# Two attention pieces instead of one after each of the first feed-forward groups

## The chip, the cores and the metric

The kernel runs on one Trainium2 chip, on 8 cores, each of which computes one of eight sequences by itself; no data passes between cores. The metric is the device time in microseconds of the slowest core.

## What is computed

One post-norm layer on x of shape 8 x 4096 x 1024 (f32): a linear attention with a decayed 64 x 64 state, then a gated feed-forward with int8-like weights, each followed by a layer norm.

```python
q = einsum('btd,sd->bts', x, Wq) + bq      # k, v alike, DS = 64
d = sigmoid(decay)
def step(S, qkv_t):                         # over t = 0..4095
    S = d[None, :, None] * S + v_t[:, :, None] * k_t[:, None, :]
    return S, einsum('bij,bj->bi', S, q_t)
attn = x + einsum('bts,ds->btd', scan_out, Wo) + bo
x = layernorm(x + attn)
wg, wu, wd = w_gate / 127, w_up / 127, w_down / 127        # HIDDEN = 3072
h = silu(x @ wg.T) * (x @ wu.T)
x = layernorm(x + h @ wd.T)
```

## The kernel before

A core walks its 4096 tokens in eight chunks of 512 tokens (`NCH` = 8). Activations are split into a bf16 high part and a bf16 low part (`x1Th`, `x1Tl`, `hTh`, `hTl`), and TensorE multiplies both with bf16 weights. The weights come as int32 and are converted once by DMAs on GpSimd's queue into bf16 scratch in HBM (`wg_s`, `wu_s`, `wd_s`); SyncE's queue loads them from there, double-buffered.

**The program order is written by hand.** A small class `Prog` collects operations; each engine then executes its own in the order in which they were added, with semaphore waits for the operations named in `deps`. VectorE, ScalarE and GpSimd also wait for their own previous operation before each one, and GpSimd's DMAs are part of that chain: its next operation waits until the DMA before it has landed.

**`ffn(c, thunks)`** is the feed-forward of chunk c. Its first part runs over 24 groups `hc` of 128 hidden units. A group has 16 gate matmuls (L617, into the first bank of `PS[hc % 2]`), 16 up matmuls (L633, the second bank), and then silu on ScalarE into `sg` (L643), the product on VectorE into `htmp` (L650, called hmul here), the high part on ScalarE into `hTh` (L658), and the low part on GpSimd into `hTl` (L665). A gate matmul waits for the silu, an up matmul for the hmul, of two groups earlier. hmul waits for the previous group's low part. Its second part, `down_pass`, multiplies by `wd` (L723) in two halves of the output columns, with `down_evac` (L743) and the layer norm `ln_tail` (L755 to L786) behind.

**The attention of chunk c + 1 is woven into `ffn(c)`.** `stage_attn(n)` returns a list of thunks, small functions that add operations. The first fifteen are, in order:

- `t_q`, `t_k` (L301, 24 matmuls each, into the two banks of `PS[2]`; evictions L313 and L322 on VectorE), called q and k here
- `t_v(0)`, `t_v(2)` (L334, L341, into `PS[3]`; the eviction L348 belongs to the second), v0 and v2
- `t_sc` (scores, L358, eviction L365), `t_kt` (transposes of k, L375, which need the evictions of k and v; eviction L381), sc and kt
- four `t_scan(s)`, scan0 to scan3: three pairs of matmuls, L392, L400, L407; L400 reads the state that the scan before wrote. VectorE then forms the new state in two operations, L414 into `tsum` and L421 into `stt2`
- `t_ao`: no matmuls; four rounds of a product on VectorE (L433), a high part on ScalarE into `aoTh` (L438), a low part on VectorE into `aoTl` (L442)
- `t_proj(0)` (L464, 6 matmuls that read `aoTh` and `aoTl`; residual on VectorE, L477, called res), `t_ln1(0)` (L497 to L523: VectorE and one square root on ScalarE), `t_proj(1)`, `t_ln1(1)`; here proj0, ln1_0, proj1, ln1_1

The other twelve (`t_proj(2)` and on, then the transposes `t_x1` and `t_xt`) are called in the first half of `down_pass` by `pump_late`. `pump(k)` calls the next k of the fifteen and does nothing once they are used up. So after the matmuls and evictions of group `hc` the kernel before calls thunk number `hc`, for `hc` 0 to 14, and TensorE meets the thunk's matmuls between two groups. The attention of chunk 0 runs alone, ahead of `ffn(0)`, all thunks one after the other (the prologue). `ffn(7)` has no thunks.

Of the kernel before, what the change touches and what calls it, by code (L numbers as in the profile page):

```python
# [106 lines left out]
def build(T_core):  # L107
# [23 lines left out]
    with es:  # L131
# [444 lines left out]
        def ffn(c, thunks):  # L576
# [4 lines left out]
            def pump(k=1):  # L581
                for _ in range(k):
                    if tq:
                        tq.pop(0)()
# [10 lines left out]
            for hc in range(NH):  # L595
# [43 lines left out]
                if hc % 2 == 1:  # L639
# [18 lines left out]
                             lambda e, hc=hc: e.copy(  # L658
                                 hTh[:, hc * CHUNK:(hc + 1) * CHUNK],
                                 htmp[:, 0:CHUNK]),  # L660
# [4 lines left out]
                            lambda e, hc=hc: e.tensor_tensor(  # L665
                                hTl[:, hc * CHUNK:(hc + 1) * CHUNK],
                                htmp[:, 0:CHUNK],
                                hTh[:, hc * CHUNK:(hc + 1) * CHUNK],
                                ALU.subtract),
# [1 line left out]
                prev_hmul[spar] = o_h  # L671
                prev_hh[1] = o_h
                hlo_by[hc] = o_h
                pump(1)

            down_by_hc = {}
            res2h = {}
# [225 lines left out]
        for c in range(NCH):  # L903
            thunks = stage_attn(c + 1) if c + 1 < NCH else []
            ffn(c, thunks)
# [62 lines left out]
```

How the kernel before makes its waits and increments, by code:

```python
            def body(eng):  # L72
                waited = {}
                prev = None
                def wait_for(d):
                    sk, v = d["sem_key"], d["cum"]
                    if waited.get(sk, -1) >= v:
                        return
                    eng.wait_ge(sems[sk], v)
                    waited[sk] = v
                for op in self.ops:
                    if op["eng"] != eng_name:
                        continue
                    for d in op["deps"]:
                        if d["eng"] == eng_name and not d["dma"] and not chain:
                            continue
                        wait_for(d)
                    if chain and prev is not None:
                        wait_for(prev)
                    if op["prewait"] is not None:
                        wait_for(op["prewait"])
                    if chain:
                        prev = op
                    instr = op["fn"](eng)
                    if op["need_inc"]:
                        instr.then_inc(sems[op["sem_key"]],
                                       16 if op["dma"] else 1)
```

## Time and profile before

| | us |
|---|---|
| median of three runs | 2522.63 |
| lowest, highest | 2481.6, 2645.06 |
| the profiled execution, its own time | 2482.14 |
| its span on the slowest core (core 7) | 2480.1 |
| spans of the eight cores | 2463.8 to 2480.1 |
| mean granted TensorE clock | 0.973 to 0.974 on all cores |

The span is the time from a core's first to its last instruction; what lies around it is 2 us. Times in a timeline count from the span's start. TensorE's matmul records are pipelined and overlap (a record of 0.38 us, the next one 0.216 later), so the pace is read from their starts. The granted clock is a share of full speed.

### The profile page before, as it was taken

What the parts mean: (1) busy time and instruction counts of PE and PEld (TensorE: products, weight loads), DVE (VectorE), ACT (ScalarE), POOL (GpSimd) and SP (SyncE); (2) the same over time, 40 slices, a digit from 0 to 9 for tenths busy, and PEclk for the clock granted to TensorE, in tenths of its full rate; (3) what the DMA queues carried; (4) which work ended last, traced back from release to release, by engine and by line L of the source; (5) the groups of instructions that cost most, each with busy time, mean ns of one, the idle gap of its engine ahead of it and who ended that gap; (6) DMA issues with size and microseconds to landing.
All of it is one profiled execution on the core that took longest, in us unless ns stands there. A gap on an engine that the chain in (4) does not pass through costs nothing.

```text
span 2480.1 us, 30677 instructions; the slowest of 8 cores (2463.8 to 2480.1 us)
## 1 busy us (share of the span) xinstructions
PE 2287.6 (92%) x11429; PEld 1082.5 (44%) x11429; DVE 538.0 (22%) x1082; ACT 382.7 (15%) x595; POOL 255.7 (10%) x244
## 2 busy tenths in 40 slices
PE   2662999999999999999999999999999999989996
PEld 1331445444444445444444444444454444434442
DVE  2400113212122123032132122121231221221102
ACT  1100122012110122012210121111220122001100
POOL 0000110011100111011100111011100111001100
PEclk9686999999999999999999999999999999999998
DMA  6896222322133222222223221231213221232212
GB/s 139 121 127 110 69 77 75 105 85 69 47 96 113 68 69 81 86 98 69 67 85 112 68 68 64 90 119 67 79 34 95 86 68 60 60 119 81 81 47 81
DMA packets 62390, 206.79 MB, mean 83 GB/s; under 512 B 7123, under 2 KB 7123, under 8 KB 60644
## 3 DMA queue, kind: packets, MB, share of 16 engines
q1 hardware_dynamic: 55748, 152.07, 19.4%
q0 software_dynamic: 6496, 52.76, 9.7%
q8 instruction: 93, 1.52, 0.2%
q14 instruction: 53, 0.43, 0.1%
HBM read 206.90 MB, written 35.65 MB: 98 GB/s over the span
## 4 chain that ended last, share of the span: by engine, by line
PE 84%; DMA 9%; DVE 3%; another core or an unknown queue 2%; issue 1%; ACT 1%; DVEq 0%; POOL 0%; ACTq 0%; SPq 0%; POOLq 0%
PE pb L617 25%; PE pb L633 25%; PE pb L723 25%; PE pb L301 3%; DMA wu_s<-wuT 3%; DMA wg_s<-wgT 2%; DMA wd<-wd_s 2%; PE pb L464 1%; PE pb L536 1%; PE pb L334 1%; DMA xA<-x 1%; PE pb L268 1%; DVE aoTl L442 1%; DVE htmp L650 0%
## 5 line engine op out<-in xcount | busy, mean ns | idle before, releaser
L633 PE MATMUL pb<-x1Th,wu 128*128 128x512 bf16 x1536 | 583.1, 380 | 67.2 <-DVE htmp L650 67.2
L723 PE MATMUL pb<-wd,hTh 128*128 128x512 bf16 x1528 | 580.0, 380 | 20.1 <-DMA wd<-wd_s 9.8
L617 PE MATMUL pb<-x1Th,wg 128*128 128x512 bf16 x1536 | 584.1, 380 | 6.5 <-ACT sg L643 5.5
L617 PE MATMUL pb<-x1Tl,wg 128*128 128x512 bf16 x1536 | 583.1, 380 | 0.0
L633 PE MATMUL pb<-x1Tl,wu 128*128 128x512 bf16 x1536 | 583.0, 380 | 0.0
L723 PE MATMUL pb<-wd,hTl 128*128 128x512 bf16 x1528 | 580.0, 380 | 0.0
L650 DVE SCALAR_TENSOR_TENSOR htmp<-pb,sg 128x512 f32<-128x512 f32 x192 | 132.7, 691 | 1124.6 <-PE pb L633 988.6
L665 POOL TENSOR_TENSOR hTl<-htmp,hTh 128x512 bf16<-128x512 f32 x192 | 229.3, 1194 | 1129.8 <-ACT hTh L658 1096.5
L633 PEld LDWEIGHTS pb<-x1Th,wu 128*128 128x128 bf16 x1536 | 150.5, 98 | 249.4 <-issue 68.7
L723 PEld LDWEIGHTS pb<-wd,hTh 128*128 128x128 bf16 x1528 | 149.5, 98 | 205.1 <-issue 35.1
L658 ACT CAST hTh<-htmp 128x512 bf16<-128x512 f32 x192 | 118.6, 618 | 747.8 <-DVE htmp L650 747.8
L617 PEld LDWEIGHTS pb<-x1Th,wg 128*128 128x128 bf16 x1536 | 150.3, 98 | 190.7 <-issue 14.3
L633 PEld LDWEIGHTS pb<-x1Tl,wu 128*128 128x128 bf16 x1536 | 150.5, 98 | 181.6 <-issue 0.8
L617 PEld LDWEIGHTS pb<-x1Tl,wg 128*128 128x128 bf16 x1536 | 150.6, 98 | 173.4 <-issue 1.1
L723 PEld LDWEIGHTS pb<-wd,hTl 128*128 128x128 bf16 x1528 | 149.6, 98 | 171.5 <-issue 0.8
L643 ACT ACTIVATE sg<-pb 128x512 f32<-128x512 f32 x192 | 114.6, 597 | 379.8 <-PE pb L617 371.3
L743 DVE SCALAR_TENSOR_TENSOR x<-pb,x 128x512 f32<-128x512 f32 x64 | 44.3, 692 | 495.7 <-PE pb L723 455.0
L193 POOL DMA_DIRECT2D out<-x x30 | 16.1, 536 | 825.5 <-DVE stats L760 690.7
L777 ACT ACTIVATE stats<-stats 128x1 f32<-128x1 f32 x32 | 6.5, 203 | 572.2 <-DVE stats L772 572.2
L279 DVE SCALAR_TENSOR_TENSOR xTl<-pb,xTh 128x1024 bf16<-128x1024 f32 x32 | 39.2, 1224 | 42.6 <-ACT xTh L274 42.5
L547 DVE SCALAR_TENSOR_TENSOR x1Tl<-pb,x1Th 128x1024 bf16<-128x1024 f32 x32 | 39.2, 1224 | 42.5 <-ACT x1Th L542 41.8
L274 ACT CAST xTh<-pb 128x1024 bf16<-128x1024 f32 x32 | 32.4, 1012 | 83.1 <-PE pb L268 83.1
(127 smaller groups left out, 1102.5 us busy)
## 6 DMA issues: line engine op xcount, KB each, us to landing
wg<-wg_s SPq DMA_DIRECT2D x96, 512.0 KB, 3.3
wu<-wu_s SPq DMA_DIRECT2D x96, 512.0 KB, 3.4
wd<-wd_s SPq DMA_DIRECT2D x192, 256.0 KB, 2.6
out<-x POOLq DMA_DIRECT2D x30, 512.0 KB, 3.0
xA<-x POOLq DMA_DIRECT2D x4, 2048.0 KB, 8.9
xB<-x POOLq DMA_DIRECT2D x4, 2048.0 KB, 8.2
wd_s<-wdT POOLq DMA_DIRECT2D x1, 6144.0 KB, 55.9
wg_s<-wgT POOLq DMA_DIRECT2D x1, 4608.0 KB, 48.1
```

The lines of the kernel that those rows point to most:

```text
L274: lambda e, s=s, pi=pi: e.copy(xTh.ap().rearrange("p (dc t) -> p dc t", dc=ND)[:, :, s * 128:(s + 1) * 128], PS[pi].ap().rearrange("p (dc ...
L279: lambda e, s=s, pi=pi: e.scalar_tensor_tensor(xTl.ap().rearrange("p (dc t) -> p dc t", dc=ND)[:, :, s * 128:(s + 1) * 128], PS[pi].ap().r ...
L301: lambda e, dc=dc, wsrc=wsrc, xsrc=xsrc, psl=psl, k=k: e.matmul(psl, wsrc[:, dc * 64:(dc + 1) * 64], xsrc[:, dc * CHUNK:(dc + 1) * CHUNK], ...
L547: lambda e, s=s: e.scalar_tensor_tensor(x1Tl.ap().rearrange("p (dc t) -> p dc t", dc=ND)[:, :, s * 128:(s + 1) * 128], PS[2].ap().rearrang ...
L617: lambda e, off=off, dc=dc, xsrc=xsrc, rot=rot, xi=xi: e.matmul(PS[rot][:, 0:512], wg[:, off:off + 128], xsrc[:, dc * CHUNK:(dc + 1) * CHUNK],
L633: lambda e, off=off, dc=dc, xsrc=xsrc, rot=rot, xi=xi: e.matmul(PS[rot][:, 512:1024], wu[:, off:off + 128], xsrc[:, dc * CHUNK:(dc + 1) * ...
L643: lambda e, spar=spar, rot=rot: e.activation(sg[:, 0:CHUNK], PS[rot][:, 0:512], AF.Silu, scale=float(QSC)),
L650: lambda e, rot=rot: e.scalar_tensor_tensor(htmp[:, 0:CHUNK], PS[rot][:, 512:1024], float(QSC), sg[:, 0:CHUNK], ALU.mult, ALU.mult),
L658: lambda e, hc=hc: e.copy(hTh[:, hc * CHUNK:(hc + 1) * CHUNK], htmp[:, 0:CHUNK]),
L665: lambda e, hc=hc: e.tensor_tensor(hTl[:, hc * CHUNK:(hc + 1) * CHUNK], htmp[:, 0:CHUNK], hTh[:, hc * CHUNK:(hc + 1) * CHUNK], ALU.subtract),
L723: lambda e, hc=hc, s=s, par=par, hsrc=hsrc, xi=xi, pbase=pbase: e.matmul(PS[pbase + s // 2][:, (s % 2) * 512:(s % 2 + 1) * 512], hsrc[:, h ...
L743: lambda e, s=s, half=half, sb2=sb2, pbase=pbase: e.scalar_tensor_tensor(x1ph(c, s, half), PS[pbase + s // 2][:, (s % 2) * 512:(s % 2 + 1) ...
```

## The change

After each of the first twelve groups, two thunks are called instead of one:

```diff
@@ -671,7 +671,7 @@
                 prev_hmul[spar] = o_h
                 prev_hh[1] = o_h
                 hlo_by[hc] = o_h
-                pump(1)
+                pump(2 if hc < 12 else 1)
 
             down_by_hc = {}
             res2h = {}
```

The fifteen thunks are used up after `hc` 7. No operation is added, removed or altered, and the dependencies of each stay the same; what changes is the place of the thunks' operations in the order of TensorE, VectorE and ScalarE. The functions called:

```python
            def pump(k=1):
                for _ in range(k):
                    if tq:
                        tq.pop(0)()
```

## Rows read from the trace of the kernel before

**Rows 1.** The page, part 1: busy us, share of the span, instructions.
```profile
PE 2287.6 (92%) x11429; PEld 1082.5 (44%) x11429; DVE 538.0 (22%) x1082; ACT 382.7 (15%) x595; POOL 255.7 (10%) x244
```

**Rows 2.** TensorE's waits: who <- for whom: us in total, times, longest.
```profile
PE pb L633 <- DVE htmp L650: 67.2, 1, 67.2
...
PE pb L464 <- DVE aoTl L442: 8.8, 8, 6.0
...
PE pb L617 <- ACT sg L643: 5.5, 1, 5.5
...
PE pb L400 <- DVE stt L421: 1.4, 3, 0.6
```

**Rows 3.** Timeline of TensorE, second chunk: start, us, instruction, [idle before].
```profile
578.69 0.38 PE L617 MATMUL pb<-x1Th,wg 128*128 128x512 bf16 x1
...
585.38 0.38 PE L633 MATMUL pb<-x1Tl,wu 128*128 128x512 bf16 x1
586.11 0.38 PE L464 MATMUL pb<-woh,aoTh 65*128 65x512 bf16 x1 [0.36 <-DVE aoTl L442]
```

**Rows 4.** Timeline of VectorE, second chunk: its start, `t_ao`, after `t_ln1`.
```profile
500.98 0.69 DVE L650 SCALAR_TENSOR_TENSOR htmp<-pb,sg 128x512 f32<-128x512 f32 x1 [1.16 <-ACT sg L643]
...
579.16 0.69 DVE L650 SCALAR_TENSOR_TENSOR htmp<-pb,sg 128x512 f32<-128x512 f32 x1 [6.31 <-PE pb L633]
...
581.17 0.94 DVE L442 SCALAR_TENSOR_TENSOR aoTl<-tsum,aoTh 64x128 bf16<-64x128 f32 x1 [0.93 <-ACT aoTh L438]
...
583.12 0.28 DVE L442 SCALAR_TENSOR_TENSOR aoTl<-tsum,aoTh 64x128 bf16<-64x128 f32 x1 [0.61 <-ACT aoTh L438]
...
585.68 0.28 DVE L442 SCALAR_TENSOR_TENSOR aoTl<-tsum,aoTh 64x128 bf16<-64x128 f32 x1 [0.61 <-ACT aoTh L438]
...
601.70 0.69 DVE L650 SCALAR_TENSOR_TENSOR htmp<-pb,sg 128x512 f32<-128x512 f32 x1 [1.40 <-PE pb L633]
```

**Rows 5.** Timeline of TensorE, last chunk, behind its wait for `sg`.
```profile
2220.98 0.59 PE L617 MATMUL pb<-x1Th,wg 128*128 128x512 bf16 x1 [5.50 <-ACT sg L643]
...
2224.76 0.38 PE L617 MATMUL pb<-x1Tl,wg 128*128 128x512 bf16 x1
```

**Rows 6.** Windows: stretch, us, busy us of PE, PEld, DVE, ACT, POOL, then PEclk, DMA.
```profile
2221.00:2225.00 4.00, 4.00 (x11) 1.42 (x12) 0.69 (x1) 1.22 (x2) 1.48 (x2) 0.53 0.32 131
2226.00:2374.00 148.00, 148.00 (x688) 67.11 (x686) 14.56 (x22) 26.72 (x44) 25.38 (x22) 1.00 0.21 68
231.60:235.00 3.40, 3.33 (x9) 1.25 (x10) 1.43 (x2) 1.57 (x3) 1.15 (x1) 0.53 0.00 0
```

**Rows 7.** Timeline of TensorE, second chunk, a scan between two groups.
```profile
570.48 0.38 PE L633 MATMUL pb<-x1Tl,wu 128*128 128x512 bf16 x1
570.79 0.43 PE L392 MATMUL pb<-at,vt 128*64 128x128 f32 x2
571.15 0.43 PE L400 MATMUL pb<-qT,stt 64*64 64x128 f32 x2
571.51 0.33 PE L407 MATMUL pb<-vt,ktok 128*64 128x64 f32 x2
571.77 0.39 PE L617 MATMUL pb<-x1Th,wg 128*128 128x512 bf16 x1
```

**Rows 8.** Timeline of VectorE at the same scan.
```profile
571.52 0.69 DVE L650 SCALAR_TENSOR_TENSOR htmp<-pb,sg 128x512 f32<-128x512 f32 x1 [6.97 <-PE pb L633]
...
572.63 0.22 DVE L421 TENSOR_TENSOR stt<-tsum,rowC 64x64 f32<-64x64 f32 x1
```

**Rows 9.** Timeline of GpSimd, first chunk, at the end of the long wait.
```profile
221.86 0.54 POOL L193 DMA_DIRECT2D xA<-x  x1 [55.92 <-DMA wd_s<-wdT]
229.51 1.15 POOL L665 TENSOR_TENSOR hTl<-htmp,hTh 128x512 bf16<-128x512 f32 x1 [7.11 <-DMA xA<-x]
```

**Rows 10.** Timeline of TensorE, first chunk, v2 and the gate behind it.
```profile
236.63 0.19 PE L334 MATMUL pb<-wvh,xTh 128*128 128x64 bf16 x1
...
238.96 0.39 PE L617 MATMUL pb<-x1Th,wg 128*128 128x512 bf16 x1
```

## Prediction

> **What bounds the kernel now.** I read the page first. TensorE is busy for 92% of the span, VectorE for 22% [rows 1], so a change pays or costs only through what TensorE waits for, or through the clock it is granted. Second, TensorE's waits [rows 2]: one wait of 67.2 us, once, in the first chunk; a 5.5 us wait in the last; and small ones. The one that matters here is the wait of the projection (L464) for `aoTl` (L442): 8.8 us in eight waits of which one is 6.0, so the other seven are 0.4 each (the first one is the prologue's). Third, the timelines around one hidden group, a scan and the `t_ao` chain, in order of time.
>
> One group (gate and up of one `hc`, 32 matmuls) starts its first at 578.69 and its last at 585.38 [rows 3]: 6.69 / 31 = 0.216 us apart, 6.9 us for 32. Everything that a thunk leaves to VectorE and ScalarE has one such group as cover, because TensorE runs the next group before it reaches the next thunk. After the first chunk nothing on TensorE has an absolute time except DMA landings of a few us; each us that TensorE stalls in a chunk is therefore a us at the end.
>
> **The change.** It adds and removes no instruction; it reorders. In each of the seven calls of `ffn` that have thunks, the fifteen early ones come in pairs: (q, k), (v0, v2), (sc, kt), (scan0, scan1), (scan2, scan3), (ao, proj0), (ln1_0, proj1), ln1_1, after `hc` 0 to 7; before, one came after each of `hc` 0 to 14. `hc` 8 to 14 lose theirs. What counts in a pair is whether the second thunk's TensorE work needs the first one's VectorE result.
>
> *Step 1, (ao, proj0).* `t_ao` has no TensorE work. It starts behind that group's hmul (L650) and its hi copy on ScalarE; then four rounds of VectorE, ScalarE, VectorE follow. In the trace the previous group ends at 578.69, hmul starts at 579.16, `aoTl`'s last part starts at 585.68 and takes 0.28 [rows 4]; proj0 starts at 586.11 [rows 3]. From the end of the group to proj0 that is 586.11 - 578.69 = 7.42 us. Before, group `hc` 11 fills it up to 585.38 + 0.22 = 585.60, so 0.51 is paid. After, proj0 stands right behind the up matmuls of `hc` 5 and TensorE stands idle for all 7.42. The same neighbours (hmul, hi copy, lo subtraction on GpSimd) run beside the chain, so I take its length unchanged. The cost is 7.42 - 0.51 = 6.91 a chunk, x7 = **48.4**. Bounds: the back-to-back run in the prologue has no hmul ahead and waits 6.0 [rows 2]; that less 0.5 gives 5.5 x 7 = 38. Above, nothing in the trace is longer than 7.42.
>
> *Step 2, clock after that stall.* The one wait of about this length outside the first chunk is the 5.5 us of the last chunk [rows 2]. TensorE resumes at 2220.98, and its matmuls come 0.43 apart until 2224.76 [rows 5], at a granted clock of 0.53 (near the 1.2 GHz level), against 1.00 (2.4 GHz) afterwards [rows 6]. Nine matmuls took 3.78 where 1.94 were due, so 1.84 lost. After the 67.2 us wait the stretch 231.60 to 235.00 has 0.53 too [rows 6], 3.40 x 0.47 = 1.60 lost. I take 1.7 a stall, x7 = **11.9**. Bounds: nothing, if the clock does not fall at all, and 2 x 1.84 x 7 = 26 if it stays down twice as long.
>
> *Step 3, scan pairs.* A scan alone takes TensorE from 570.79 to 571.77, 0.98 us [rows 7]. Its state update on VectorE starts at 572.63, because tsum stands behind hmul (571.52, 0.69) in VectorE's order [rows 8]. It takes 0.22 and so ends at 572.85. The next scan's second matmul pair (L400) needs that state; with the 0.15 from VectorE's end to TensorE's start (585.96 to 586.11 at `t_ao`) it starts at 573.00, and its 0.36 and the last pair's 0.26 end at 573.62. That is 2.83 from 570.79; two scans apart cost 0.98 x 2 and one more switch into a waiting thunk, 0.09 (570.48 to 570.79 is 0.31 instead of 0.22 [rows 7]), so 2.05. The pair costs +0.78; two pairs a chunk, 14 in all, **10.9**. Bounds: 14 x 0.43 = 6, the idle time at L400 in the prologue's run (below 0.5 each: 1.4 in three), and 14 x 1.2 if hmul is late by half its length.
>
> *Step 4, pairs that don't wait.* q and k, v0 and v2 have no order between them; sc needs q and k, done a group earlier; kt needs k and v, done a group earlier too. Each such pair saves a switch of 0.09 on each side, about 0.35 a chunk, **-2.5** in all (nothing to -5).
>
> *Step 5, VectorE after the moved thunks.* `t_ln1` now comes in the same gap as proj1, so res1 (1024 columns, so by hmul's 0.69 for 512 an estimated 1.4 us) stands behind ln1_0 on VectorE, and hmul of the next group behind both. In the trace hmul at 601.70, which followed ln1, had still waited 1.40 us for TensorE with VectorE idle [rows 4]; after, a further 6 x 0.216 = 1.3 us of proj1 lies between, and who waits for that hmul is the up matmul two groups on. Nothing is paid; without this cover it would be at most 1.4 x 7 = 10. At a chunk's start hmul of `hc` 0 is late (500.98, behind the previous chunk's layer norm) [rows 4]; the second group on must wait for it. It is covered today with q and k between the groups, and after with k earlier and v besides, so it is only covered better.
>
> *Step 6, the 67.2 us wait.* It ends when GpSimd, which held back `hTl` of `hc` 0 until its queue of weight conversions and the x load had landed, gets to it at 229.51 [rows 9], after which hmul of `hc` 1 follows. That time is set by DMA and stays. Up to there TensorE did q, k, v0 and the gate of `hc` 3 before; after, it does q, k, v0, v2 and sc, and then kt waits for v's eviction, which is behind hmul of `hc` 1 on VectorE. Behind the release then come: 0.5 for that eviction, and the gate, 16 x 0.216 = 3.46, in place of v2, which took 236.63 to 238.96 = 2.33 [rows 10], and sc, eight small fp32 matmuls, at the scan's 0.36 a pair 1.4. Sum: 3.96 - 3.73 = **+0.2**; between -3.7 (if kt doesn't wait) and +2.
>
> **The sum.** 48.4 + 11.9 + 10.9 - 2.5 + 0.2 = 68.9 us. The profiled execution took 2482.14 us (span 2480.1), so 2551 us, a factor of 1.028. That execution lies 40 us under the median of the three runs shown (2522.63) and equals the fastest; if the changed kernel's runs scatter likewise, their median is 2551 + 40 = 2591.
>
> **The rivals.**
> *A, the clock does not fall, or falls for much longer.* Without step 2 the time is 2539; with twice its price 2563. The two waits above speak for one fall each of the size taken. Chance 0.12 together.
> *B, not slower: TensorE runs the gate matmuls of `hc` 6 while proj0 waits.* Then steps 1 and 2 are gone, and 3 to 6 leave 2482 + 8.6 = 2491. It decides once over 20 us of the 48 are hidden. Against it: while L633 waited 67.2 us in the first chunk [rows 2], v2's matmuls (L334), which wait for nothing, stood behind it in program order and came only at 236.63 [rows 10]. Chance 0.03.
> *C, the chain shortens.* In the first round `aoTl` takes 0.94 beside GpSimd's subtraction, in the others 0.28 [rows 4]; if the idle TensorE or a shifted GpSimd makes the rounds quicker, at the prologue's 6.0 us the sum is 59, the time 2541. Under 49.6 us (2%) it is no longer slower by what can be measured; that needs the clock's price gone as well. Chance of that 0.05.
> *D, the denser stretch draws a lower clock.* After the change `hc` 8 to 14 run without thunks, 7 x 6.9 x 7 = 338 us of matmuls that had small gaps. Against it: the last chunk, with no thunks at all, holds a granted clock of 1.00 from 2226 to 2374 [rows 6]. How far a disturbed run can go is shown by the highest run before, 2645; with the sum on top 2714. Chance 0.05.
> The Trainium skill, "TensorE: Matmul & The Clock Gate" (section "Seeing it yourself"), says that a die goes to 13/16 of the clock once three of its cores run dense matmuls, and stays there; by that rule this estimate for the 338 us would be 338 x 3/13 = 78 us more. The trace does not agree: all eight cores ran the same dense matmuls, and this one shows 1.00 [rows 6].
>
> **How the numbers follow.** My forecast, the stall with its clock fall, has 0.75. Its own range is 2535 (lower bounds of steps 1 and 3, 53.6 in all) to 2570 (upper bounds of steps 2 and 3). The predicted time is 2551. Because the measured median may stand 40 us above the undisturbed execution, as before, the range reaches to 2592 above; A, and C's upper part, lie inside it. B and the far end of D are left out. What a measurement of this kernel can tell from no change is about 2%, 50 us. Slower by more: 0.75 + A 0.12 + D 0.05 = 0.92, less 0.02 for a low outcome of A: 0.90. Within 2%: C 0.05, B 0.03 and that 0.02, less a part for luck: 0.09. Faster: 0.01.
>
> **What would show it.** Step 1: TensorE's waits hold L464 for L442 eight times with seven of about 7.1 us, 56 us in all instead of 8.8. Step 2: the granted clock is near 0.5 for 3 to 4 us after each of them, so seven new dips a core. Step 3: L400 waits for `stt` L421 14 times more, 0.5 to 0.8 each. Step 5: no new TensorE wait for hmul. Step 6: the wait in the first chunk is put to L375, near 68 us, and ends at the same time. The prediction is wrong if L464's wait stays short, or if the stretch from one chunk's first gate matmul to the next's grows by less than 7 or more than 13 us (9.8 forecast: 68.7 / 7).

## The result, and the profile after

The changed kernel takes 1.028 times as long as the one before (95% interval 1.027 to 1.030). Its profiled execution took 2550.93 us against 2482.14 before, 68.8 us more; the forecast was 2551. The median of its ten runs is 2553.1, and that of ten runs of the kernel before 2482.91, so the 40 us that the prediction allowed above the profiled execution were not needed. In some executions the cores of one die, or of both, are granted a lower clock (here down to a mean of 0.82 on a die, 2930.91 us), and the ratios in this document leave these out.

The page, part 1, of the changed kernel, answers to [rows 1]:

```profile
PE 2300.6 (90%) x11429; PEld 1089.4 (43%) x11429; DVE 538.1 (21%) x1082; ACT 382.7 (15%) x595; POOL 255.7 (10%) x244
```

The counts are the same; TensorE is busy 13 us longer, though it does the same matmuls, which already points at the clock. The other 56 us are time in which it is not busy. TensorE's waits in the changed kernel (who <- for whom: us in total, times, longest), to be read against [rows 2]:

```profile
PE pb L375 <- DVE vt L348: 66.4, 1, 66.4
PE pb L464 <- DVE aoTl L442: 57.2, 8, 7.6
...
PE pb L400 <- DVE stt L421: 10.4, 17, 0.6
...
PE pb L723 <- DVE htmp L650: 9.6, 8, 1.5
...
PE pb L617 <- ACT sg L643: 5.5, 1, 5.5
```

proj0's wait for `aoTl` has gone from 8.8 to 57.2 us, +48.4. The scans' wait for the state has fourteen new members and +9.0 us. The long wait of the first chunk is now put to kt and has kept its length. No new wait for hmul has come: the 9.6 us at L723 stand in the trace of before too.

The timeline of TensorE in the second chunk (start, us, instruction, idle before) shows what the largest of them looks like:

```profile
555.39 0.38 PE L633 MATMUL pb<-x1Tl,wu 128*128 128x512 bf16 x1
563.38 0.58 PE L464 MATMUL pb<-woh,aoTh 65*128 65x512 bf16 x1 [7.62 <-DVE aoTl L442]
...
565.90 0.63 PE L617 MATMUL pb<-x1Th,wg 128*128 128x512 bf16 x1
...
569.31 0.56 PE L617 MATMUL pb<-x1Th,wg 128*128 128x512 bf16 x1
569.71 0.38 PE L617 MATMUL pb<-x1Tl,wg 128*128 128x512 bf16 x1
```

Between the up matmuls of `hc` 5 and proj0 nothing runs. After that proj0's six matmuls and nine of the gate's go at about 0.43 us each, and only at 569.71 the pace of 0.216 returns. The windows of 10 us behind each of the seven resumptions, and as the eighth the one behind the wait for `sg` in the last chunk (columns as in [rows 6], PEclk is the last but two), give the granted clock:

```profile
266.62:276.62 10.00, 10.00 (x33) 3.93 (x34) 1.23 (x2) 0.60 (x1) 0.00 (x0) 0.70 0.01 2
563.38:573.38 10.00, 9.99 (x32) 3.84 (x33) 1.23 (x2) 0.60 (x1) 0.00 (x0) 0.69 0.01 2
860.00:870.00 10.00, 10.00 (x32) 3.89 (x33) 1.23 (x2) 0.60 (x1) 0.00 (x0) 0.67 0.00 0
1156.50:1166.50 10.00, 10.00 (x31) 3.85 (x32) 1.23 (x2) 0.60 (x1) 0.00 (x0) 0.65 0.00 0
1452.67:1462.67 10.00, 10.00 (x37) 4.11 (x38) 1.23 (x2) 0.60 (x1) 0.00 (x0) 0.78 0.01 2
1749.01:1759.01 10.00, 10.00 (x35) 4.03 (x36) 1.23 (x2) 0.60 (x1) 0.00 (x0) 0.75 0.00 0
2043.92:2053.92 10.00, 10.00 (x31) 3.74 (x32) 1.23 (x2) 0.60 (x1) 0.00 (x0) 0.64 0.00 0
2289.82:2299.82 10.00, 10.00 (x39) 4.20 (x40) 2.07 (x3) 2.46 (x5) 2.85 (x3) 0.82 0.13 53
```

10 x (1 - clock) is the time lost in each: 3.0 us on average over the seven, 1.8 in the eighth. The prediction had taken 1.7 for each of the seven. These are the waits of one core; the eight cores together are looked at with e6 and e7.

The scan pair, timeline of TensorE, answers to [rows 7]:

```profile
536.68 0.43 PE L392 MATMUL pb<-at,vt 128*64 128x128 f32 x2
537.05 0.43 PE L400 MATMUL pb<-qT,stt 64*64 64x128 f32 x2
537.40 0.33 PE L407 MATMUL pb<-vt,ktok 128*64 128x64 f32 x2
537.57 0.38 PE L392 MATMUL pb<-at,vt 128*64 128x128 f32 x2
538.59 0.40 PE L400 MATMUL pb<-qT,stt 64*64 64x128 f32 x2 [0.64 <-DVE stt L421]
538.92 0.33 PE L407 MATMUL pb<-vt,ktok 128*64 128x64 f32 x2
539.18 0.39 PE L617 MATMUL pb<-x1Th,wg 128*128 128x512 bf16 x1
```

It takes 539.18 - 536.68 = 2.50 us, where 2.83 was expected.

**One number for each part.** Behind the first chunk the stretch from a chunk's first gate matmul to its first down matmul repeats to a few tenths of a us in the kernel before; where the clock falls it varies by up to 1.5 us, hence the averages. It holds all the moved thunks, so it measures each edit more finely than the whole time does. On the profiled core of before it runs from 770.56 to 962.25 (third chunk), 191.69 us; after, from 789.25 to 991.49, 202.24. Averaged over the eight cores and the third to sixth chunk, from the starts in the timelines (e1 to e7 are the experiments below):

| kernel | us | over before |
|---|---|---|
| before | 191.69 | |
| changed | 201.99 | +10.30 |
| all pairs but (ao, proj0) (e1) | 192.15 | +0.46 |
| only (ao, proj0) (e2) | 201.42 | +9.73 |
| only the scan pairs (e3) | 192.62 | +0.93 |
| only the three free pairs (e4) | 191.29 | -0.40 |
| changed, wait filled with matmuls (e5) | 199.00 | +7.31 |
| changed, wait ahead of the gate (e6) | 201.14 | +9.45 |
| changed, short ao chain (e7) | 199.03 | +7.34 |

The edits add up: 9.73 + 0.93 - 0.40 = 10.26 for 10.30 measured. Added over all seven chunks, with +9.8 in the first and +9.6 in the last of them, the stretch grows by 70.9 us; the other stages came out about 2 us shorter, a difference whose cause stays open, and that leaves the 68.8. From one chunk's first gate matmul to the next's, which is the measure that the prediction named, the growth is 9.9 us on average over the seven chunks and eight cores, against 9.8 forecast.

### The profile page after: what moved, and what is told of

It is laid out like the page before. It is cut to its first block, busy times and chain, and to the rows that moved or that the text cites. A ratio compares the mean times of both kernels' runs of the same rounds, so it can differ in the third digit from the quotient of the medians.

```text
span 2549.1 us, 30697 instructions; the slowest of 8 cores (2531.1 to 2549.1 us)
## 1 busy us (share of the span) xinstructions
PE 2300.6 (90%) x11429; PEld 1089.4 (43%) x11429; DVE 538.1 (21%) x1082; ACT 382.7 (15%) x595; POOL 255.7 (10%) x244
## 4 chain that ended last, share of the span: by engine, by line
PE 83%; DMA 9%; DVE 3%; another core or an unknown queue 2%; issue 2%; ACT 1%; DVEq 0%; POOL 0%; ACTq 0%; SPq 0%; POOLq 0%
PE pb L617 26%; PE pb L633 25%; PE pb L723 24%; DMA wg_s<-wgT 3%; PE pb L301 2%; DMA wu_s<-wuT 2%; DMA wd<-wd_s 2%; PE pb L464 2%; PE pb L536 1%; DVE htmp L650 1%; PE pb L334 1%; DMA xA<-x 1%; PE pb L268 1%; DVE aoTl L442 1%
## 5 line engine op out<-in xcount | busy, mean ns | idle before, releaser
L617 PE MATMUL pb<-x1Th,wg 128*128 128x512 bf16 x1536 | 592.6, 386 | 6.5 <-ACT sg L643 5.5
L723 PE MATMUL pb<-wd,hTh 128*128 128x512 bf16 x1528 | 579.0, 379 | 19.5 <-DMA wd<-wd_s 9.6
L617 PE MATMUL pb<-x1Tl,wg 128*128 128x512 bf16 x1536 | 591.1, 385 | 0.0
L723 PE MATMUL pb<-wd,hTl 128*128 128x512 bf16 x1528 | 579.0, 379 | 0.0
L723 PEld LDWEIGHTS pb<-wd,hTh 128*128 128x128 bf16 x1528 | 149.3, 98 | 203.1 <-issue 32.7
L723 PEld LDWEIGHTS pb<-wd,hTl 128*128 128x128 bf16 x1528 | 149.4, 98 | 171.0
L464 PE MATMUL pb<-woh,aoTh 65*128 65x512 bf16 x64 | 29.3, 459 | 64.6 <-DVE aoTl L442 57.2
L375 PE MATMUL pb<-idn,kT 64*128 64x64 f32 x32 | 3.5, 233 | 66.4 <-DVE vt L348 66.4
```

Source lines behind the costliest of these rows:

```text
L464: lambda e, s=s, hh=hh, asrc=asrc, wsrc=wsrc, first=first, last=last: e.matmul(PS[2][:, hh * 512:(hh + 1) * 512], asrc[:, s * 128:(s + 1) ...
L617: lambda e, off=off, dc=dc, xsrc=xsrc, rot=rot, xi=xi: e.matmul(PS[rot][:, 0:512], wg[:, off:off + 128], xsrc[:, dc * CHUNK:(dc + 1) * CHUNK],
L723: lambda e, hc=hc, s=s, par=par, hsrc=hsrc, xi=xi, pbase=pbase: e.matmul(PS[pbase + s // 2][:, (s % 2) * 512:(s % 2 + 1) * 512], hsrc[:, h ...
```

## The experiments

All are compared with the kernel before on the same chip.

**Which pair it is.** Four schedules, each one line in place of the change's:

```diff
-                pump(2 if hc < 12 else 1)
+                pump(2 if hc < 5 else 1)          # e1: all pairs but (ao, proj0) and behind
+                pump(2 if hc == 10 else 1)        # e2: only (ao, proj0)
+                pump(2 if hc in (6, 7) else 1)    # e3: only the scan pairs
+                pump(2 if hc < 3 else 1)          # e4: only (q, k), (v0, v2), (sc, kt)
```

> Thunks come two at a time after groups 0 to 4 only (q,k | v0,v2 | sc,kt | scan0,scan1 | scan2,scan3), then one at a time: ao after group 5, proj0 after group 6. Theory T (the loss is the pair ao, proj0: the wait of proj0 for the ao chain, 6.9 us more in each of 7 chunks, and the clock fall behind it, about 3 us each by the profile after): almost all of the 69 us comes back, only the scan pairs stay (14 x 0.45 us, less the saved switches), so 2482 to 2488 us, ratio to before 1.000 to 1.002. Rival R (the loss comes from moving all thunks early, into the first groups, and from the groups without thunks, whatever pair they stand in): 40 us or more stay, over 2520 us.

Measured: ratio 0.9998 (0.997 to 1.002), 2481.81 us in the profiled execution. TensorE's waits:

```profile
PE pb L400 <- DVE stt L421: 10.4, 17, 0.6
...
PE pb L464 <- DVE aoTl L442: 8.9, 8, 6.0
```

The scans wait as in the changed kernel, proj0 as in the one before, and the loss is gone but for the 0.46 us a chunk of the table, 3 us in all, though ten thunks stand as early as in the changed kernel and more groups run without a thunk than before. That they were moved forward and that the groups behind are bare costs nothing.

> Only ao and proj0 come together, after group 10; every other thunk keeps one group of its own, as before (those behind proj0 move up by one group). Theory T: 7 x (6.9 + about 3) = 70 us over before, 2548 to 2555 us, ratio 1.027 to 1.029, the same as the whole change. Rival R: a small loss, under 2500 us.

Measured: ratio 1.026 (1.022 to 1.031), 2549.39 us. The wait is the changed kernel's to the tenth:

```profile
PE pb L464 <- DVE aoTl L442: 57.2, 8, 7.6
```

This one adjacency is nearly all of the loss. With e1 it is shown from both sides: taken out of the change, the loss goes; put alone into the kernel before, it comes.

> Only the scans come in pairs, after groups 6 and 7, all else one at a time. By the profile after, a pair takes 2.50 us on TensorE where two scans apart take 2.05 to 2.15: 14 x 0.35 to 0.45 = 5 to 6 us over before, ratio 1.002 to 1.0025. By the prediction on record it is 14 x 0.78 = 10.9 us, ratio 1.0044.

Measured: 1.002 (1.000 to 1.004), about 5 us; the stretch says 0.93 x 7 = 6.5. The figure from the profile after holds; the one on record, 10.9, was too high.

> Only the three pairs with no wait between them (q,k | v0,v2 | sc,kt), then one at a time. Theory: a small gain from saved switches, 0.35 us a chunk or 2.5 us, plus up to 4 us from work drawn ahead of the long wait of the first chunk: 2476 to 2482 us, ratio 0.997 to 1.000. Rival: moving them is not free (VectorE late at the chunk's start), ratio over 1.001.

Measured: 0.9974 (0.9950 to 0.9999), so a small gain, 6 us with an interval from nothing to 12. The stretch shows 0.40 x 7 = 2.8 us of it, or 3.7 when all seven chunks are added; the rest lies within the interval.

**The clock apart from the wait.** Thirty matmuls are put between ao and proj0, into a bank that is free at that time, and their result is not read:

```diff
                 st["ev_ao"] = ev
                 bankR[4] = ev
+                for k in range(30 if n > 0 else 0):
+                    p.add("tensor",
+                          lambda e: e.matmul(
+                              PS[3][:, 512:1024], wkh[:, 0:128],
+                              x1Th[:, 0:CHUNK], start=True, stop=True),
+                          deps=[bankR.get(7)] if k == 0 else [],
                          tag="fill%d_%d" % (n, k))
```

> The changed kernel, with 30 matmuls of 128x512 into a free PSUM bank between ao and proj0 in each of the 7 chunks; their results are not used, and the output is that of the kernel. They last 30 x 0.216 = 6.5 us of the 7.4 us that proj0 waits, so the wait keeps its length and TensorE is idle for under 1 us. Theory: the clock stays at 1.00, and proj0 and the gate matmuls behind it take 1.3 and 3.46 us instead of 2.5 and 5.3; 3.05 x 7 = 21 us less than the changed kernel, 2529 to 2533 us, ratio to before 1.019 to 1.021. By the price of step 2 on record (1.7 each) it is 12 us less, 2539, ratio 1.023. If the clock is not the cause of the slow matmuls: 2551.

Measured: 1.0204 (1.018 to 1.023), 2532.82 us in the profiled execution, 18 less than the changed kernel's. The window where proj0 and the gate run in the second chunk, behind the filled wait:

```profile
562.50:569.00 6.50, 6.46 (x30) 2.94 (x31) 1.23 (x2) 0.60 (x1) 0.00 (x0) 1.00 0.00 0
```

and the timeline of TensorE ahead of it:

```profile
554.76 6.64 PE L452 MATMUL pb<-x1Th,wkh 128*128 128x512 bf16 x30
562.54 0.38 PE L471 MATMUL pb<-woh,aoTh 65*128 65x512 bf16 x1 [1.14 <-DVE aoTl L442]
```

From the end of the group to proj0 that is 562.54 - 554.76 = 7.78 us, as in the changed kernel (563.38 - 555.39 - 0.22 = 7.77). So the chain ends when it did and proj0 waits as long. Yet the clock stays at 1.00 behind all seven of these waits on all eight cores, and the stretch is 201.99 - 199.00 = 2.99 us shorter. So 3.0 of the 9.7 us a chunk are the clock's and not the wait's, and the other 6.7 are the wait's 6.9, less about 0.2, an estimate for the switch that a pair saves. The engine has more matmuls to do and the kernel is faster: idle time is what the clock falls for.

**What sets how long the clock stays low.** The last chunk's wait costs 1.8 us of clock on this core and the new ones 3.0. Two things differ: the new waits are longer (7.3 us on average against 5.5), and behind them stand proj0's matmuls, with 65 rows, where the old one has the gate's, with 128. In e6 the same wait stands ahead of the gate:

```diff
                             dep = [l_g, x1T_done.get(c), bankR.get(2 * rot)]
+                            if hc == 6:
+                                dep.append(ao_box.get(c + 1))
@@
                 bankR[4] = ev
+                ao_box[n] = ev
@@
-                pump(2 if hc < 12 else 1)
+                pump(1 if hc == 5 else 2)
```

> The changed kernel, but after group 5 ao alone; the first gate matmul of group 6 waits for ao's result too, and proj0 and ln1_0 come after group 6, proj1 and ln1_1 after group 7. So the same wait of 7.4 us stands ahead of full 128-row gate matmuls and not ahead of proj0's 65-row ones. Theory a (how long the clock stays low is set by the wait's length and moment): the same loss of about 3 us behind each wait, 2548 to 2553 us. Theory b (proj0's matmuls, which use 65 of 128 rows, keep the clock low for longer): 1.5 to 1.9 us lost behind each wait as in the last chunk before the change, so 8 to 10 us less, 2540 to 2543 us.

Measured: 1.0265 (1.024 to 1.030), 2545.87 us. Its windows of 10 us behind each resumption:

```profile
265.96:275.96 10.00, 9.99 (x33) 3.87 (x34) 0.00 (x0) 0.60 (x1) 0.00 (x0) 0.70 0.01 2
564.23:574.23 10.00, 10.00 (x36) 4.04 (x37) 0.35 (x1) 0.60 (x1) 0.00 (x0) 0.77 0.01 2
860.39:870.39 10.00, 10.00 (x34) 3.91 (x35) 0.00 (x0) 0.60 (x1) 0.00 (x0) 0.73 0.00 0
1155.89:1165.89 10.00, 10.00 (x39) 4.21 (x40) 0.69 (x1) 0.69 (x2) 0.00 (x0) 0.83 0.00 0
1452.14:1462.14 10.00, 10.00 (x37) 4.08 (x38) 0.57 (x1) 0.60 (x1) 0.00 (x0) 0.79 0.01 2
1746.74:1756.74 10.00, 10.00 (x40) 4.23 (x41) 0.69 (x1) 0.86 (x2) 0.00 (x0) 0.84 0.00 0
2040.96:2050.96 10.00, 10.00 (x33) 3.88 (x34) 0.00 (x0) 0.60 (x1) 0.00 (x0) 0.71 0.00 0
```

2.3 us lost on average instead of 3.0, and 5 us less in the whole: between the two theories. What runs behind the wait matters; the seven values go from 1.6 to 3.0, so seven are few, and the table below e7 takes all eight cores.

In e7 the wait is made shorter, with proj0 behind it:

```diff
-                for s in range(NSUB):
-                    ...  # VectorE product, ScalarE copy, VectorE subtraction, 128 columns each
+                for s in range(NSUB):
+                    t0 = ...tensor_tensor(aot[:, s * 128:(s + 1) * 128], PS[2][...], d0t4[:, :], ALU.mult)
+                th = ...copy(aoTh[0:64, :], aot[:, :])
+                ev = ...scalar_tensor_tensor(aoTl[0:64, :], aot[:, :], 1.0, aoTh[0:64, :], ALU.mult, ALU.subtract)
```

> The changed kernel with a shorter ao chain: four products on VectorE into a tile of 512 columns, then one copy on ScalarE and one subtraction on VectorE, in place of four rounds of three. By the rows before: hmul ends 1.2 us behind the group, four products about 1.5, the copy 0.6 to 0.7, the subtraction 0.7 to 1.0, semaphores 0.3: proj0 waits 4.4 to 4.8 us instead of 7.4. Theory (the loss is the length of this chain): 18 to 21 us less than the changed kernel, and up to 12 more if the clock stays low for a shorter time; 2518 to 2533 us, ratio to before 1.015 to 1.021. Rival (the wait is for something else behind the chain): 2551.

Measured: 1.0206 (1.018 to 1.023), 2531.88 us, 19 less than the changed kernel. TensorE's wait, and the chain on VectorE in the second chunk:

```profile
PE pb L462 <- DVE aoTl L442: 34.2, 8, 4.3
```

```profile
555.26 0.69 DVE L648 SCALAR_TENSOR_TENSOR htmp<-pb,sg 128x512 f32<-128x512 f32 x1 [6.62 <-PE pb L631]
556.06 1.45 DVE L433 TENSOR_TENSOR aot<-pb,d0t 64x128 f32<-64x128 f32 x4
558.44 0.68 DVE L442 SCALAR_TENSOR_TENSOR aoTl<-aot,aoTh 64x512 bf16<-64x512 f32 x1 [0.93 <-ACT aoTh L439]
```

The wait is the length of this chain, and 3 us off the chain are 3 us off the stretch (201.99 - 199.03): on average proj0 now waits 4.3 us, where it waited 7.3. The clock's share hardly shrank with it. Windows as above, three of its seven:

```profile
265.10:275.10 10.00, 10.00 (x34) 3.94 (x35) 1.23 (x2) 0.60 (x1) 0.00 (x0) 0.71 0.01 2
...
1145.89:1155.89 10.00, 10.00 (x34) 4.03 (x35) 1.23 (x2) 0.60 (x1) 0.00 (x0) 0.72 0.00 0
...
2025.38:2035.38 10.00, 10.00 (x31) 3.81 (x32) 1.23 (x2) 0.60 (x1) 0.00 (x0) 0.66 0.00 1
```

The seven mean 0.69, 3.1 us lost. The same sum, 10 x (1 - clock) in the 10 us behind a resumption, for every such wait on all eight cores:

| kernel | wait, and what runs behind it | idle us | waits | us lost: mean (lowest to highest) |
|---|---|---|---|---|
| before | last chunk, the gate | 5.5 | 8 | 2.1 (1.6 to 2.5) |
| all thirteen | last chunk, the gate | 5.5 | 104 | 2.1 (1.4 to 3.0) |
| e6 | for `aoTl`, the gate | 7.3 | 56 | 2.1 (1.4 to 3.0) |
| changed | for `aoTl`, proj0 | 7.3 | 56 | 3.0 (2.2 to 3.8) |
| e2 | for `aoTl`, proj0 | 7.3 | 56 | 2.9 (2.2 to 3.8) |
| e7 | for `aoTl`, proj0 | 4.3 | 56 | 2.8 (1.7 to 3.4) |

The length of the wait makes no difference that these samples show: 2.1 at 5.5 and at 7.3 us ahead of the gate, 2.8 and 3.0 at 4.3 and 7.3 us ahead of proj0. What runs behind it does: 0.8 to 0.9 us more when proj0's six matmuls come first, and e6's stretch is shorter than the changed kernel's by the same 0.85 us. So theory b had the mechanism, and its time was too low because it took 1.5 to 1.9 us for the price ahead of the gate, where the mean is 2.1. Whether it is the 65 rows of proj0's matmuls or something else about them, no run separates.

**A faster kernel: the long wait of the first chunk.** The runs above leave one large wait, 66 to 68 us on the slowest core, at the first chunk of every kernel. It hangs on GpSimd, which waits for the landing of its own last DMA before each next operation, so that `hTl` of `hc` 0 stands behind a conversion of down weights that nobody needs for over 150 us more (it lands at 221, and the first down matmul starts at 387.6). In e8 GpSimd no longer waits for any DMA of its own, except where `deps` names one:

```diff
-                    if chain and prev is not None:
+                    if chain and prev is not None and not prev["dma"]:
```

> The kernel before, with GpSimd no longer waiting for the landing of its own previous DMA before its next operation (the waits for named dependencies stay). The 67 us wait of the first chunk was the low part of group 0 queued behind weight conversions whose landing GpSimd waited for. Theory: that wait goes, and what remains are waits for converted weights where they are first needed; 45 to 67 us less than before, 2415 to 2437 us, ratio 0.973 to 0.982. Rival (TensorE would next wait for the conversions themselves, which keep the DMA engines 91% busy in that stretch): a gain under 20 us, ratio over 0.992.

Measured: 0.994 (0.990 to 0.998), 2466.97 us. The rival was right:

```profile
PE pb L633 <- DMA wu<-wu_s: 35.1, 1, 35.1
...
PE pb L617 <- DMA wg<-wg_s: 14.3, 1, 14.3
```

With all conversions issued at once, the small loads of converted weights that are issued before the last conversion has landed (201 us) take 46 to 148 us, and the wait moves from GpSimd to DMA. In e9 the conversions keep their order and only the last two DMAs are not waited for:

```diff
+                    if chain and prev is not None and not (
+                            prev["dma"] and prev["tag"][:5] in ("cv_wd", "ldx2")):
```

> The kernel before, with GpSimd not waiting for the landing of two DMAs only: the conversion of wd and the x load of chunk 2, the last two ahead of the low part of group 0. The conversions of gate and up weights keep their order, one after the other, and land by about 165 us as before. Theory: the low part of group 0 comes at 165 to 170 us instead of 229, the 67 us wait shrinks to under 10, and the wd conversion (56 us of DMA) runs beside the first groups; 50 to 65 us less than before, 2417 to 2432 us, ratio 0.974 to 0.980. Rival (as in the run with all waits gone, weight loads of the groups queue behind the conversion): TensorE waits 20 us or more for wg or wu loads, and the gain is under 40 us, ratio over 0.984.

Measured: its profiled execution took 2455.54 us, 27 less than before, and another one 2454.12; that is too little for an interval. GpSimd comes to `hTl` at once, as the theory said (timeline of GpSimd, cf. [rows 9]):

```profile
164.57 0.54 POOL L194 DMA_DIRECT2D wd_s<-wdT  x1 [27.61 <-DMA wu_s<-wuT]
165.10 0.55 POOL L194 DMA_DIRECT2D xA<-x  x1
165.66 1.17 POOL L666 TENSOR_TENSOR hTl<-htmp,hTh 128x512 bf16<-128x512 f32 x1
```

but soon a gate load is late that was issued beside the down conversion. The wait, and the DMA issues between 165 and 215 us (how many, KB each, median us to landing):

```profile
PE pb L618 <- DMA wg<-wg_s: 26.4, 1, 26.4
```

```profile
wd_s<-wdT POOLq DMA_DIRECT2D x1, 6144.0 KB, 60.8
...
wg<-wg_s SPq DMA_DIRECT2D x2, 512.0 KB, 48.9
```

Over the whole kernel before the median of such a load is 3.3 us. The theory was right about GpSimd and wrong about the time; the wait and the gain are the rival's. e10 adds the three free pairs of e4 and the short chain of e7.

> The same, with the three pairs that don't wait (q,k | v0,v2 | sc,kt), all later thunks one at a time, and the shorter ao chain. Beyond the kernel with the two waits gone: 2.5 to 4 us from the pairs and 7 x 0.5 = 3.5 us from proj0's remaining wait; 5 to 8 us less than that kernel.

Measured: 0.985 (0.983 to 0.987), 2444.76 us, 11 less than e9's; somewhat more than expected. In e11 the down conversion is cut in eight and spread over the groups:

```diff
+        def convert_wd(j):
+            half, lo = j // 4, (j % 4) * 3
+            d = dma("gpsimd", wd_s[half, lo:lo + 3], wdT_h[half, lo:lo + 3], tag="cv_wd%d" % j)
+            for i in range(lo, lo + 3):
+                cv_d[(half, i)] = d
@@
                 hlo_by[hc] = o_h
+                if c == 0 and 1 <= hc < 9:
+                    convert_wd(hc - 1)
@@
-                                  deps=[wd_par.get(par), cv_wd],
+                                  deps=[wd_par.get(par), cv_d[(half, pi)]],
```

> The last kernel, with the conversion of wd in eight pieces, one issued on GpSimd's queue after each of the groups 1 to 8 of the first chunk. In the two kernels with the wait gone, TensorE next waited 26 to 29 us for a gate weight load and 5 to 8 us for an up load, both issued beside the whole wd conversion (56 us of DMA). Theory: a load then finds at most one piece (7 us of DMA) ahead of it, and with a pair of groups of slack (14 us) neither wait is left; 30 to 40 us less than the last kernel, 2405 to 2416 us, ratio to before 0.970 to 0.974. Rival (the DMA engines are the bound of the whole first chunk, in whatever order): the wait comes back in pieces, over 2430 us.

Measured: 0.978 (0.975 to 0.982), median 2429.35 us. That is 2.2% less than before (1.8 to 2.5% by the interval) and the fastest of all. The longest wait for a load in e10 (first line) and what is left of it in e11 (the others), each on its profiled core:

```profile
PE pb L616 <- DMA wg<-wg_s: 29.5, 1, 29.5
```

```profile
PE pb L623 <- DMA wg<-wg_s: 7.8, 1, 7.8
...
PE pb L639 <- DMA wu<-wu_s: 3.8, 1, 3.8
```

The wait fell by more than half and did not go. The time lies at the edge of what the rival expected (over 2430) and well above the theory's 2405 to 2416: with the conversion in pieces, three loads beside them still took 21 to 28 us to land.

## Why the prediction was right, point by point

**Step 1, (ao, proj0)**: right to a tenth. 48.4 us forecast; +48.4 in the wait, as e2 shows alone and e1 by its absence. The stretch puts it at 6.7 x 7 = 47, since the pair also saves a switch that the step did not count.

**Step 2, the clock**: the mechanism was right, the size was the worst term of the sum: 1.7 us a stall forecast, 3.0 measured (21 in all instead of 11.9, inside the bound of 26). The step took the two falls of one core in the trace of before [rows 5, 6], both ahead of full matmuls, as the price behind proj0 as well. e5 shows that the whole 3.0 is the clock's. Of the 1.3 us that were missing, 0.9 come from what follows the wait, as e6 shows. The other 0.4 are the sample: in the trace of before the last chunk's wait costs 2.1 on average over the eight cores, where the step took 1.7. A price that varies from wait to wait (2.2 to 3.8 in the changed kernel) was read as a constant from two samples.

**Step 3, scans**: right in kind, too high in size: 10.9 forecast, 6.5 measured. The working was sound and its sample was not. It took hmul's start from [rows 8], 571.52, which is 1.04 us behind the last up matmul's at 570.48 [rows 7]. In all the other 27 scans of that core hmul starts 0.69 behind it. The scan before on VectorE, in the kernel before:

```profile
563.18 0.69 DVE L650 SCALAR_TENSOR_TENSOR htmp<-pb,sg 128x512 f32<-128x512 f32 x1 [6.62 <-PE pb L633]
564.02 0.21 DVE L414 TENSOR_TENSOR tsum<-stt,pb 64x64 f32<-64x64 f32 x1 [0.15 <-DVE htmp L650]
564.34 0.22 DVE L421 TENSOR_TENSOR stt<-tsum,rowC 64x64 f32<-64x64 f32 x1
```

Its first matmul pair starts at 562.79, so the state's start lies 1.55 behind it, where 572.63 - 570.79 = 1.84 was used. With 1.55 the pair comes to 2.54 us, and 2.50 was measured. Of the 28 scans of that core the only late one had been picked.

**Step 4, free pairs**: -2.5 forecast, -2.8 to -3.7 by the stretch, -6 (0 to -12) by the whole time. Right as far as this can be told.

**Step 5**: no new wait for hmul; right.

**Step 6**: the wait is put to L375, 66.4 us, as forecast; the first chunk grew by 9.8 where the third to sixth grew by 10.3, in e1 and e4 too by about 0.4 less than those, so the place was worth about -0.4 against +0.2 forecast.

The sum of 68.9 against 68.8 is better than its terms. The clock was 9 us too low; against it stand the scans, 4 too high, the switch at the main pair, 1 us, and other stages, 2 us shorter, that nobody forecast. That these cancel to a tenth is luck; that the main term, 70% of the sum, was right is not. The upper end of its own range, 2570, comes to 2571 from its terms, which changes nothing. Of the signs named ahead, the dips of the clock came, but for about 6 us behind each wait (3.0 lost at a granted clock of 0.5) rather than 3 to 4.

**The rivals.** A's upper part (the clock low for longer) is what came, within its price. B (TensorE runs on past the waiting proj0) is refuted by the timeline. C, a quicker chain under an idle TensorE, did not come: the chain's first subtraction still takes 0.94 us and the rest 0.28 each. D, a lower clock for the dense stretch, did not come: behind each dip the granted clock is 1.00, and e1, with fourteen bare groups a chunk where before had nine, is not slower. The rule of the Trainium skill, "TensorE: Matmul & The Clock Gate" (section "Seeing it yourself"), on a die that goes to 13/16 of the clock under dense matmuls on three cores, is not what the profiled execution shows: all eight cores ran the bare groups at 1.00.

## What to carry to other kernels

When work is woven into a matmul stream by hand, what counts is not how early a piece comes but whether a group of matmuls stands between a piece that leaves a result on VectorE and the one on TensorE that reads it. Look for the longest chain with no TensorE work in it, measure from the end of the matmuls ahead of it to the first matmul that reads it, and keep at least that much matmul work between. Price such a stall at its length plus what the clock costs behind it, by several samples and not by two.

## What the runs showed of the hardware that was not expected

- The cost of the clock behind a wait does not follow the wait's length (2.8 and 3.0 us lost behind 4.3 and 7.3 us, 2.1 behind 5.5 and 7.3 us), but does depend on what runs behind it: 3.0 us when proj0's six matmuls of 65 rows come first, 2.1 when full ones do, each from 56 waits of 7.3 us.
- Thirty useless matmuls in the idle time made the kernel 18 us faster (2532.82 against 2550.93), because the clock then stays at 1.00.
- A weight load of 512 KB, 3.3 us in the median of the page, took 44 to 52 us when it was issued beside the down conversion on another queue (e9), and TensorE waited 26 us for it, 35 in e8; taking away the order between those conversions moved the wait more than it removed it.
